# Inverse roots on GpSimd, a joint gelu, overlapped half layers and paired maxima in a one-core transformer

**Trace summary.** How to read it: one execution, slowest core, us unless ns; L and a number is a source line. 1 busy time by engine, 2 the same in 40 slices (tenths; PEclk the granted TensorE clock), 3 DMA queues, 4 the chain that set the end, 5 groups by cost and what they waited for, 6 DMA issues and landing times. The chain is left out here.

```text
span 5858.5 us, 71875 instructions
## 1 busy us (share of the span) xinstructions
PE 4873.0 (83%) x27966; PEld 1973.3 (34%) x27966; DVE 2998.2 (51%) x7385; ACT 2794.5 (48%) x3652; POOL 133.1 (2%) x140
## 2 busy tenths in 40 slices
PE   1588888888888879898888888888888889896685
PEld 1122323232232335444232322323223344443453
DVE  3355555555555665543655655555555655543112
ACT  1375565656556533232666565565665613132110
POOL 2000000000000000000000000000000000000311
PEclk9798889888898879878898998989889879677898
DMA  4520211202112031311111020210202131412242
GB/s 170 189 66 1 62 42 39 62 14 66 29 34 80 5 70 36 71 31 55 45 42 42 21 79 4 59 58 23 62 14 66 20 56 42 77 37 77 83 106 76
DMA packets 240183, 323.52 MB, mean 55 GB/s; under 512 B 66231, under 2 KB 219811, under 8 KB 236528
## 3 DMA queue, kind: packets, MB, share of 16 engines
q1 hardware_dynamic: 220848, 257.40, 16.4%
q10 hardware_dynamic: 12864, 52.67, 2.6%
q0 software_dynamic: 6144, 9.02, 0.8%
HBM read 186.54 MB, written 136.84 MB: 55 GB/s over the span
## 5 line engine op out<-in xcount | busy, mean ns | idle before, releaser
L1029 ACT ACTIVATE E<-PS 128x768 f32<-128x768 f32 x2592 | 2021.9, 809 | 1929.7 <-PE PS L833 1444.1
L1207 DVE TENSOR_REDUCE MX<-PS 128x1 f32<-128x384 f32 x2304 | 1204.4, 550 | 1031.8 <-PE PS L864 1026.0
L847 PE MATMUL PS<-E,VV 128*32 128x384 f32 x10368 | 1242.9, 552 | 5.4 <-ACT E L1029 4.9
L864 PE MATMUL PS<-AK,AQ 64*128 64x384 f16 x2880 | 815.9, 372 | 195.3 <-DVE MX L1204 46.5
L833 PE MATMUL PS<-AQ,AK 64*128 64x384 f16 x2880 | 518.7, 359 | 105.8 <-ACT E L1029 81.4
L833 PE MATMUL PS<-CLR 64*128 64x384 f16 x2304 | 412.8, 359 | 214.6 <-ACT E L1029 188.4
L833 PEld LDWEIGHTS PS<-AQ,AK 64*128 64x128 f16 x2880 | 138.7, 95 | 847.0 <-ACT E L1029 460.8
L1204 DVE TENSOR_REDUCE MX<-PS 128x3 f32<-128x384 f32 x576 | 301.7, 552 | 232.9 <-PE PS L871 166.0
L927 PE MATMUL PS<-XT,Wqkcv 96*96 96x384 f32 x816 | 380.3, 560 | 39.2 <-DVE MX L1207 32.8
L847 PEld LDWEIGHTS PS<-E,VV 128*32 128x32 f32 x10368 | 218.1, 113 | 475.5 <-issue 455.3
L833 PEld LDWEIGHTS PS<-CLR 64*128 64x128 f16 x2304 | 111.3, 95 | 783.0 <-ACT E L1029 472.9
(11 more groups left out here) (197 smaller groups left out, 4622.8 us busy)
## 6 DMA issues: line engine op xcount, KB each, us to landing
scratch_PDI<-PARTS SPq DMA_DIRECT2D x220, 288.0 KB, 3.3
CLR<-scratch_PDI SPq DMA_DIRECT2D x136, 192.0 KB, 3.8
scratch_XD<-DW ACTq DMA_DIRECT2D x12, 1914.0 KB, 30.3
DW<-scratch_XD SPq DMA_DIRECT2D x32, 576.0 KB, 6.6
AK<-scratch_PDI SPq DMA_DIRECT2D x80, 192.0 KB, 3.4
AQ<-scratch_PDI SPq DMA_DIRECT2D x80, 192.0 KB, 3.7
CLR<-scratch_PDI SPq DMA_DIRECT2D x136, 96.0 KB, 2.7
w<-in_W SPq DMA_DIRECT2D x16, 768.0 KB, 5.6
```

Source lines behind the costliest of these rows:

```text
L847: last = v.eng.matmul(PS[32 * j:32 * j + 32, AVB, 0:HALF], VV[:, v.attn, kt, (g * G + j) * (DH + 1):(g * G + j) * (DH + 1) + 32], half_of( ...
L864: last = v.eng.matmul(out, AQ[rows(par), pair, qt * P:(qt + 1) * P], AK[rows(par), pair, half * HALF:(half + 1) * HALF], start=True, stop= ...
L1029: v.inc(v.eng.activation(halves(exp_tile(u)), src, ACT.Exp, bias=bias, scale=scale), "e_act")
L1207: v.inc(dve.tensor_reduce(MX[:, half, h * NT + qt:h * NT + qt + 1], src, AX.X, ALU.max), "max_dve")
```

**Timings so far.**

| what | value |
|---|---|
| median of 3 runs | 5842.21 us (5825.86 to 5869.68) |
| profiled execution, its span | 5860.37 us, 5858.5 us |
| TensorE matmuls busy | 4873.0 us, 83% |
| VectorE busy | 2998.2 us, 51% |
| ScalarE busy | 2794.5 us, 48% |
| GpSimd busy | 133.1 us, 2% |
| of ScalarE: exponentials of the scores | 2021.9 us, 2592 of them |
| of ScalarE: table loads of the layers | 351.6 us, 274 of 1.283 us |
| mean granted TensorE clock | 0.864 |

**Task.**

```python
for i in range(L):                                   # L = 4, H = 12 heads of 16
    q, k, v, c = (heads(x @ W[i] + b[i]) for W, b in ((Wq, bq), (Wk, bk), (Wv, bv), (Wc, bc)))
    cn = jnp.linalg.norm(c, axis=-1, keepdims=True)
    s1 = 1.0 - jnp.einsum('bhld,bhrd->bhlr', c, c) / (cn * jnp.swapaxes(cn, -1, -2)) + eye
    p1 = jax.nn.softmax(s1, axis=-1)
    p2 = jax.nn.softmax(jnp.einsum('bhld,bhrd->bhlr', q, k) * scale, axis=-1)
    ctx = jnp.einsum('bhlr,bhrd->bhld', 0.5 * p1 + 0.5 * p2, v)
    attn_out = layer_norm(ctx @ Wo[i] + bo[i] + x, g1[i], b1[i])
    h = jax.nn.gelu(attn_out @ Wi[i] + bi[i], approximate=False)
    x = layer_norm(h @ Wo2[i] + bo2[i] + attn_out, g2[i], b2[i])
```

**Change tried.** Inverse roots (layer norms and the norms of c) are taken on GpSimd by three Newton steps from an integer guess, in place of a logarithm and an exponential on ScalarE. The product c is now computed token by token, squared on GpSimd, summed on VectorE, scaled on GpSimd, and then transposed on TensorE. The hidden layer of the second half has a buffer of its own, and the two gelu calls follow each other. The events of all phases form one stream, in which the next phase begins right behind the last unit of the one before, and the maxima are issued in twos.

```diff
-            out += maxima(int(upto(u) + 1e-6))
+            out += maxima(int(upto(u) + 1e-6) // 2 * 2)
...
-        for m in range(NM):
+        for m in range(NM if half == 0 else NM - 2):
...
-        yield from (gap(1.5), item(0, "ge", half), gap(4))
...
+    yield from (gap(1), item(0, "ge", 0))
+    for m in (NM - 2, NM - 1):
+        for c in range(2):
+            yield item(0, "f1", m, 1, c)
+    yield item(0, "ge", 1)
+    for n, (half, tiles) in enumerate(((0, (0, 1)), (0, (2,)), (1, (3,)), (1, (4, 5)))):
+        for k in range(3 * len(tiles)):
+            yield item(0 if n == 0 and k < 4 else 0.64, "f2", half, tiles, k)
...
+    for t in range(NT):
+        yield item(0.64, "cn", t, n)
+        if t % 2:
+            yield item(0, "cs", t // 2)
+            if t > 1:
+                yield item(0, "cd", t // 2 - 1)
+    yield from (gap(2), item(0, "cd", 2), item(0, "cr"))
+    for pair in range(3):
+        yield item(0, "cm", pair)
...
+            at += behind if steps else max(place) + 1
+        order = [event for n in range(max(max(early), max(late)) + 1) for event in early[n] + late[n]]
+        for k in [k for k, event in enumerate(order) if event[1:3] == ("ge", 0)]:
+            order = self.held(order, k)
...
+        moved = [event for event in order[avs[0]:k] if event[1] in ("av", "evac", "norm")]
+        stay = [event for event in order[avs[0]:k + 1] if event[1] not in ("av", "evac", "norm")]
+        return order[:avs[0]] + stay + moved + order[k + 1:]
...
-        HT = F[:].rearrange("p a t -> p (a t)").rearrange("p (m t) -> p m t", m=NM)
...
+        HT = [F[:].rearrange("p a t -> p (a t)").rearrange("p (m t) -> p m t", m=NM),
+              PARTS_[:].rearrange("p a b t -> p (a b t)").bitcast(F32)[:, 0:NM * HALF].rearrange(
+                  "p (m t) -> p m t", m=NM)]
...
-                    v.inc(act.activation(SD[:], MV[:, :, 1], ACT.Ln, bias=EPS[:, eps:eps + 1]), "lnl_act")
-                    v.wait_ge("lnl_act", nln)
-                    v.inc(act.activation(SD[:], SD[:], ACT.Exp, scale=-0.5), "lnr_act")
...
+        def newton_rsqrt(v, y, n, times, last):
+
+            pool = v.eng
+            guess, t = (NEWTON[:, k].rearrange("p a b -> p (a b)")[:, 0:n.shape[1]] for k in (1, 2))
+            v.link(pool.tensor_scalar(guess.bitcast(I32), n.bitcast(I32), -0.5, 1597463007.0, ALU.mult, ALU.add),
+                   "pool_step")
+            for k in range(3):
+                v.link(pool.tensor_tensor(t, guess, guess, ALU.mult), "pool_step")
+                v.link(pool.tensor_tensor(t, t, n, ALU.mult), "pool_step")
+                v.link(pool.tensor_scalar(t, t, -0.5, 1.5, ALU.mult, ALU.add), "pool_step")
+                ins = pool.tensor_tensor(guess if k < 2 or times != 1.0 else y, guess, t, ALU.mult)
+                if k < 2 or times != 1.0:
+                    v.link(ins, "pool_step")
+            if times != 1.0:
+                ins = pool.tensor_scalar(y, guess, times, None, ALU.mult)
+            last(ins)
...
+            if event == "ln_r":
...
+                v.link(pool.tensor_scalar(n, MV[:, :, 1], (1e-5, 1e-12)[eps], None, ALU.add), "pool_step")
+                newton_rsqrt(v, SD[:], n, 1.0, lambda ins: v.inc(ins, "lnr_pool"))
+            elif event == "cs":
...
+                v.inc(pool.tensor_tensor(SQT[:, ts, :], T2[:, ts, :], T2[:, ts, :], ALU.mult), "cs_pool")
+            elif event == "cr":
...
+                newton_rsqrt(v, flat(3), NORM2[:].rearrange("p a b -> p (a b)"), SPREAD, lambda ins: v.link(ins, "pool_step"))
+            elif event == "cm":
...
+                v.inc(pool.tensor_tensor(c, c, by, ALU.mult), "cm_pool")
```

More of the change, by code:

```diff
@@ L114, in transpose_items, with load_items @@
     yield gap(1.5)
+def load_items(tail):
+    for g in range(NG):
+        yield item(0, "ldq", g)
+        if tail and g < 2:
+            yield item(0, "win", g)
+    yield gap(3)
 def post_items(s, rest):
@@ L139, in post_items, with product_items, split_items @@
         yield item(0, "w_rest")
+def product_items(o, m, n):
+    for half in range(2):
+        for c in range(2):
+            yield item(0.64, "cf", o, m, half, c, n)
+def split_items(o, m):
+    for piece in range(3 if o == "q" else 2):
+        yield from (item(0, "split", o, m, piece), gap(0.7))
+    yield item(0, "store", o, m)
 def pre_items(s, n, loads, first):
     yield from transpose_items("X", n)
[L145 to L157, removed]
+    for t in range(NT):
[7 more added lines that the diff above has]
+        yield item(0, "cm", pair)
+    yield from product_items("q", 0, n)
+    yield from product_items("q", 1, n)
+    yield from split_items("q", 0)
+    yield from product_items("k", 0, n)
+    yield from split_items("q", 1)
     for m in range(2):
         for half in range(2):
[L160 to L175, removed]
+            yield from (item(0.33, "ct", m, half), gap(0.5))
+        if m == 0:
+            yield item(0, "store", "c", 0)
+            if loads:
+                yield item(0, "ldc", 0)
+            yield from split_items("k", 0)
+            yield from product_items("k", 1, n)
+    yield item(0, "store", "c", 1)
     if loads:
@@ L178, in pre_items @@
         yield item(0, "ldc", 2)
+    yield from split_items("k", 1)
+    for t in range(NT):
+        yield item(0.64, "vp", t, n)
     if first:
@@ L209, in tail_pre_items @@
     yield from transpose_items("A1", n + 1)
[L211 to L225, removed]
+    yield from product_items("q", 0, n + 1)
+    yield from product_items("q", 1, n + 1)
+    yield from split_items("q", 0)
+    yield from product_items("k", 0, n + 1)
+    yield from split_items("q", 1)
     for t in range(NT):
@@ L337 @@
     read: tuple
[L340 to L366, removed]
@@ new lines, with all_phases @@
+SLOT = {"P": (None, 0), "A0": (0, 1), "B": (1, 0), "A": (0, 1), "B3": (1, 0), "AT": (0, 1), "BT": (1, 0), "Z": (None, 1)}
+NLOOP = L - 1
+@dataclass(frozen=True)
+class Phase:
+    kind: str
+    rest: int = None
+    first: int = None
+    batch: int = None
+    out: int = None
+def all_phases():
+    yield Phase("P", batch=0)
+    for p in range(B // 2):
+        yield Phase("A0", first=1, batch=2 * p + 1, out=2 * p)
+        for l in range(NLOOP):
+            yield Phase("B")
+            yield Phase("A", rest=l + 1, first=l + 2)
+        yield Phase("B3", batch=2 * p)
+        yield Phase("AT", rest=L, batch=2 * p + 1)
+        yield Phase("BT", batch=2 * p + 2, out=2 * p + 1)
+    yield Phase("Z", out=B)
@@ L367, in __init__ @@
+PHASES = list(all_phases())
+class Stream:
+    BANKED = {"max": "max_dve", "bias": "mt_dve", "norm": "norm_dve", "yo": "y_dve", "f1": "h_dve", "f2": "y2_dve",
+              "cn": "cn_dve", "ct": "ch_dve", "vp": "vp_dve", "w1": "relu_act", "w2": "pr_act", "w3": "w3_dve",
+              "rr": "rr_dve", "wo": "wo_dve", "lg": "lg_dve", "cf": "f_act", "xt": None}
+    def __init__(self):
         self.events = []
-        self.latest = [None] * 3
+        self.per = [defaultdict(int) for _ in PHASES]
+        self.total = defaultdict(int)
+        latest = [None] * 3
@@ L369, in __init__ @@
         closed_at = [-1] * 3
         open_bank = {}
-        for n, (name, *x) in enumerate(order):
+        for n, (i, name, *x) in enumerate(self.ordered()):
             uses, first, last = self.part(name, x)
@@ L385, in __init__ @@
                     closed_at[bank] = n
[L386 to L389, removed]
+                    del open_bank[i, name]
+                x = x + [Use(5 + bank, first, last, before, self.total["ring_ps"], latest[bank])]
+            self.count(i, name, x)
+            self.events.append((i, name, *x))
+        self.names = sorted({name for per in self.per for name in per})
@@ new lines, in __init__, with ordered @@
+        self.base = []
+        now = {name: {"w_first": 64, "w_rest": 80}.get(name, 0) for name in self.names}
+        for per in self.per:
+            self.base.append(dict(now))
+            for name in self.names:
+                now[name] += per[name]
+        self.end = now
+    def ordered(self):
+        early, late = defaultdict(list), defaultdict(list)
+        at = 0
+        for i, phase in enumerate(PHASES):
+            steps, dense = ORDER[phase.kind]
+            cost = sum(item[0] for item in dense if item[0] is not None)
+            gaps = sum(item[1] for item in dense if item[0] is None)
+            rate = cost / (DENSE_END[phase.kind] - gaps) if steps else 1.0
+            assert rate > 0, (phase, gaps)
+            place, x, behind = defaultdict(list), 0.0, 0
+            for c, what in dense:
+                if c is None:
+                    x += what
+                else:
+                    place[max(int(x), 0)].append((i, *what))
+                    x += c / rate
+            for n in range(max(len(steps), max(place) + 1)):
+                step = [(i, *event) for event in (steps[n] if n < len(steps) else ())]
```

(239 more changed lines are left out.)

939 lines of the change are left out of this document (373 added, 566 removed).

**After the run.** Run time went down by 3.5%.

The changed kernel took 5639.01 us in the median (5625.79 to 5646.28, 4 runs) against 5838.59 us before, about 200 us less. The ratio over the runs is 0.9648, 95% interval 0.9606 to 0.9690 (the two medians alone give 0.966). Its profiled span is 5637.3 us. TensorE is busy for 4664.9 us (4873.0 before) and idle for 972 us (985 before), ScalarE is busy for 2368.3 us (2794.5), VectorE for 2985.1 (2998.2) and GpSimd for 450.6 (133.1).

The account below looks back on a forecast made before the run. TensorE was taken to bound the layers; 190 (pairs) + 140 (ScalarE) + 40 (seam) - 20 (clock) = 350 us gained, giving 5490 us, with 5310 to 5660 for eight times in ten.

Parts of the forecast that it names:

- Direction and bound: Whole kernel: faster by over 1% at chance 0.88; TensorE bounds the layers, busy 349 of 400 us.
- Pairs of maxima: Maxima matmuls on TensorE: issued together, each nears 0.18 us instead of 0.28; 190 us gained after the ring's share.
- the ring of three PSUM banks: Maxima's banks, freed only after a 0.55 us reduction: takes back some of the pairs' about 235 us, leaving 190.
- ScalarE's relief: ScalarE: some 310 us of table loads and about 125 us of small operations go, mostly hidden; 140 us gained.
- a steady rhythm that stays: TensorE's scores waiting 270 us for exponentials: part of that wait is steady rhythm and remains after the change.
- A clock that falls by 20 us: TensorE: when busier it is granted less clock, 0.88 at 349 us busy, 0.83 at 365; 20 us taken back.
- A GpSimd chain "much like" what it replaces: Inverse roots: some 14 small GpSimd steps last about 3.5 us, much like the two loads and two operations replaced.
- way to the other side: 88 GpSimd chains, two to three times slower, cost some 350 us, clock 0.83: near 5900 us; slower given 0.06.
- The seam between phases: Between half layers, 20 times: about 2 us each by estimate, 40 us gained.
- The rewriting of c, put at nothing on TensorE: Product c and its norms: the forecast's sum has no term for TensorE work saved here.

**Why the prediction came near the time, and which steps of it failed.**

The main cause of the 200 us is the joint gelu with TensorE's products laid into it. Before, each gelu stood alone between changes of ScalarE's table; 28 of the 32 stopped TensorE, 26 of them for 4.8 to 4.9 us, and behind each of these stops its clock fell to 1.2 GHz. The joint one keeps ScalarE away for 8.3 us, but TensorE has 7.6 us of products in it and keeps 2.4 GHz. With the two calls apart again (their products in the old order, the value products no longer held back for the stop) the changed kernel lost 129 us of its gain, with 28 stops again, most of 3.1 to 3.3 us. A second cause are the table loads of the norms of c: 102 loads put back into the changed kernel, with nobody waiting for their results, cost 85 us. Against this, the layer norms' roots on GpSimd, as they stood in the order, lost 92 us compared with the same kernel with those roots on ScalarE. These parts make 122 of the 200 us.

The forecast was 5490 us in 5310 to 5660, and 5639.01 us came, a gain of 200 us where 350 were counted. Direction and bound held: TensorE, busy for 83% of both kernels, set the pace, and its busy time fell by 208 us. The terms did not hold, and it is in part luck that the time lies inside the range: 190 us for the pairs that the changed kernel does not have and 92 us lost at the roots stood against a relief of ScalarE that was worth more than counted (129 and 85 us instead of 140), a clock that rose, and 78 us that no run explains.

- *Pairs of maxima, 190 us gained.* The forecast took 235 us of TensorE's busy time away and gave 45 back for the ring of three PSUM banks. Put into the kernel before alone, the pairs brought 83 us, and the maxima's busy time fell by 111. Issued one by one again in the changed kernel, the maxima made it no slower (5615.75 us, a ratio of 0.9595 where the change has 0.9648): their busy time rose by 74 us and the idle time before them fell by 71. So the step that failed is the price, twice: the pairs overlap less than the scores do (0.24 us for each maximum where the forecast comes to 0.20), and what they save is waited for. The maxima wait for VectorE's reductions, 0.55 us each, and a shorter matmul lets TensorE arrive earlier at the same bank. Where VectorE is late anyway, as in the changed kernel, all is given back. Whether the pairs pay once the reductions are early again was not tried.
- *ScalarE's relief, 140 us of the 270 us of waits.* The waits fell by 228 us (270 to 42), and the gelu and the loads of c alone were worth 129 and 85 us. The term was too small in two ways: it took half of the waits for a steady rhythm that stays, and it priced a wait at its own length. With the gelus apart again the wait is 93 us longer, and TensorE is also busy for 76 us more with the same work. Behind the stop that was looked at, TensorE's granted clock is 0.50 for some time, and the value products of two units take 1.51 us instead of 0.85.
- *A clock that falls by 20 us because TensorE is busier.* It rose, from 0.88 to 0.94 in the layers at the same busy time (349 and 351 of 400 us), and the time at half clock fell from about 1590 to 1240 us. The value products, 10368 as before, took 1191.8 us in place of 1242.9, and the scores 891 in place of 932. The forecast had compared two different stages and read the busy share as the cause. In the later stage, with the attention with relative positions, the clock stayed low (0.83 before, 0.81 after), for a reason that was not looked into. What stood before the falls looked at here was an idle TensorE. The Trainium skill says the same on "TensorE: Matmul & The Clock Gate", Part 1: the throttled state is the default, and activity releases it; the traces agree (0.00 us busy in one slice, 0.52 of the clock in the next).
- *A GpSimd chain "much like" what it replaces.* Its own length was well bounded, 3.9 us against 3.5 forecast (there are 71 chains, 54 of layer norms and 17 of c, not 88). What it replaces was not: in 43 of the 54 roots ScalarE had fetched the logarithm's table before the statistics came, so the root took 1.8 us from data to result, not the 3.1 of two loads and two operations. And the order gave VectorE only one step between root and normalisation; it stood there, the reductions stood behind it, and TensorE stood up to 4.7 us before a bank. With the normalisation two steps later in the order, and GpSimd's work unchanged, the kernel took 5556.51 us, a ratio of 0.9481 to the kernel before instead of 0.9648. The forecast's way to the other side, slow chains in front of TensorE's ordered list, came true in part, by the wait and not by the length of the chain.
- *The seam between phases, 40 us.* With each phase again behind all events of the one before, the ratio was 0.9643 against 0.9648: less than the 35 us that can be told apart.
- *The rewriting of c, put at nothing on TensorE.* The forecast counted what leaves TensorE's own list and named the maxima alone. By its rows the products q, k, c and v and the norm sums of c were busy for 550 us before (380.3, 94.1 and 75.8), and the products with the new transposes of c are for 485 after (261.4, 186.1 and 37.7). No run undoes this, so what it is worth in time stays open.

On the loads: the Trainium skill, "ScalarE: Activation LUTs", section "Table sets: the hidden batching unit", says that a logarithm followed by an exponential needs one load, since one set holds both. The traces differ: before the change 54 layer-norm logarithms and their 54 exponentials each had a load of their own, 69.3 us each, and the measurement decides.

The parts don't add up as a sum. Of the 200 us, 78 are explained by no run; the rewriting of c (squares, sums and scaling on other engines, no norm matmuls on TensorE) is the nearest candidate, and it was not tried by itself. And the 83 us of the pairs in the old kernel are not there in the new one. In the old kernel the pairs also shortened TensorE's stops at the layer norms' roots, from 2.6 us 24 times to 1.8 at the most, and the changed kernel has no such stops; that, and that TensorE runs sooner into the next wait, is the likely reason, but it is read from the traces and not tried apart.

**What to carry to other kernels.**

When one engine must leave a shared rhythm for a few microseconds, as ScalarE for a change of table, put such stops together and lay other work of the bounding engine into them; one long stop that was filled cost less here than two short ones that were not. When a small chain goes to an idle engine, compare it from data to result, not by the work it takes away, and place its consumer in an in-order engine's list well behind it: moving the consumer by two steps was worth 1.7% here. A saving in busy time on the bounding engine counted here only where the next buffer was free by then; look at what the engine's following wait is for.

**What the runs showed of the hardware that was not expected.**

In the places shown TensorE's granted clock fell to 0.50 right after stops of 4.8 and 3.9 us, and groups of the same matmuls then took 1.5 to 1.8 times as long (0.50 against 0.34 us, 1.51 against 0.85). So a stop there cost more than its length. ScalarE's table load of 1.283 us starts without waiting for the semaphore of the activation it is for: with the layer norms' roots put back on ScalarE one began at 1200.59, and its activation at 1202.86 after 0.99 us of waiting. Small GpSimd operations on 128 x 6 elements took 0.20 us, and in a chain one started every 0.28 us.
